# Rows of h turned by loads in quarters and DVE's 32x32 transpose, the router one slot later

## The chip, the cores and the metric

The kernel runs on one core of one Trainium2 chip. The metric is the device time of one execution in microseconds; lower is better. The core's engines are PE (matmul), DVE (elementwise, reductions), ACT (activations and copies), POOL (here index work and indirect DMAs) and SP (issues most DMAs). Each runs its own instructions in program order and meets the others at semaphores.

## The reference, cut to what matters

There are 2048 tokens (4 sequences of 512) of width 512. Two steps are computed, both in float32:

```python
x = x + 0.6 * sigmoid(si[:, :, None] + sj[:, None, :] + b) + 0.4 * layernorm(x)   # si, sj from ctx_512
h = layernorm(x)
shared = silu_mul(h @ shared_gate_up.T, 1408) @ shared_down.T * sigmoid(h @ shared_gate_vec.T)
# router: softmax(h @ gate_w.T) over 16 experts, the 4 largest, renormalised
sparse = sum over chosen experts e of silu_mul(h @ w_gu[e].T, 352) @ w_d[e].T * cw[:, e]
out = x + shared + sparse
```

Every matmul with h as an input sums over the 512 features of h. PE sums over partitions, so h must stand with features on the partitions, while layernorm leaves it with tokens there: each tile of h has to be turned.

## The kernel before, in words

**Tiling.** The tokens are 16 tiles of 128 (`TILES`), in 4 blocks of 4 tiles (`BLOCKS`, `GROUP`). The features are 4 chunks of 128 (`KC`). The 1408 inner columns of the shared network are 11 chunks (`SCH`), so the shared part has 44 slots (`SLOTS`), one per block and chunk. The hand-written loop `for s in range(SLOTS)` stands in the program of every engine; in this document "slot s" is iteration s, and T8 is the moment at which PE begins slot 8.

**Splitting.** Each float32 operand is kept as a high and a low part (fp32r), and `three()` makes a product from three matmuls (L1162 to L1164). ACT writes the high part, DVE subtracts to get the low one: weights by `shared_hi` (L430) and `shared_lo` (L723), h by `shared_ht_hi` (L439) and `shared_ht_lo` (L731), the activations by `shared_at_hi` (L452) and `shared_at_lo` (L745).

**One slot on PE.** `gate_or_up(s, 0)` (12 matmuls of 128x512), `gate_or_up(s, 1)` (12), `shared_down(s - 1)` (12). Between these, at fixed slots, stand the transposes of h for a later block, the router and small things:

- `BASE = {1: 0, 2: 4, 3: 8}`: the work that prepares block g is placed at slots `base + n`. At base+6 ACT makes the normalised rows of the block (`h_rows`, L415) in `hn_ring`, four buffers of 128x512. At base+7 SP stores them to `h_dram` (`store_h`, L341), from where the experts gather them later; at base+7 and base+8 PE turns them, four 128x128 transposes a tile (`transpose_rows`, L1173), all tiles through the single PSUM bank `ps_tr`; ACT and DVE copy and split each tile into `sht`.
- `ROUTER_AT = {0: 0, 1: 9, 2: 13, 3: 17}`: in that slot PE runs `router` (eight matmuls into `ps_tr`, L1181 and L1182); one slot later DVE copies the result to `lg_t` (`keep_router`, L759) and PE transposes it (`transpose_logits`, L1190), ahead of `shared_down`; in the next slot DVE adds the parts (`keep_logits`, L766 and L767). Since `transpose_rows` uses the same bank, at base+7 it waits for `logits_kept`.
- Block 0 is turned before slot 1 by PE, each tile in a bank of its own.

**DVE's chain.** From slot 19 to 32 DVE works out the routing in small steps (softmax, choice, counts, slot numbers, the walk over experts). After slot 28 POOL scatters 64 columns of slot numbers (L1396) and gathers rows of h (L1413) for the experts. SP waits at slot 34 for the walk and loads the first expert's weights.

**The expert part** follows slot 43 and is not touched by the change.

**SP's queue** is in program order too: in slot s it loads the weights of slot s + 4 (`load_chunk`, L322, after `shlo_done` of slot s + 1), then what else stands in that slot.

Of the kernel before, what the change touches and what calls it, by code (L numbers as in the profile page):

```python
# [7 lines left out]
F32 = mybir.dt.float32  # L8
# [56 lines left out]
ROUTER_AT = {0: 0, 1: 9, 2: 13, 3: 17}  # L65
COUNTS_AT = 21
# [4 lines left out]
def build(nc, x, ctx_t, w_ij, bias, gate_t, sh, gu, dn, out):  # L71
# [4 lines left out]
    with ExitStack() as ctx:  # L76
# [66 lines left out]


# [51 lines left out]
        hn_out = [sem(f"hn_out{q}") for q in range(GROUP)]  # L196
        pad_out = sem("pad_out")
# [73 lines left out]
        def ht_bank(t):  # L271

            return ps_tr if t >= GROUP else ps_gu[2] if t == GROUP - 1 else ps_sy[t]
# [36 lines left out]
        def _(sp):  # L310
# [76 lines left out]
        def _(act):  # L387
# [19 lines left out]
            def h_rows(t):  # L407
# [3 lines left out]
                else:  # L411
                    act.wait_ge(chains_done, t // GROUP)
                    act.wait_ge(ht_done, t - GROUP + 1)
# [19 lines left out]
            def shared_ht_hi(t):  # L433

                act.wait_ge(ht_done, t + 1)
                bank_of = ht_bank(t)
# [3 lines left out]
                                     bank_of[:, :].rearrange("p (k t) -> p k t", k=KC), ACT.Copy).then_inc(hthi_done, 1)  # L440
# [55 lines left out]
            for s in range(SLOTS):  # L496
# [22 lines left out]
                for g, base in BASE.items():  # L519
# [11 lines left out]
                    if s == base + 7:  # L531
                        shared_ht_hi(t)
                    if s == base + 8:
                        shared_ht_hi(t + 2)
                for b, first in ROUTER_AT.items():
# [5 lines left out]
                for g, base in BASE.items():  # L541
                    t = g * GROUP
                    if s == base + 7:
                        shared_ht_hi(t + 1)
                    if s == base + 8:
                        shared_ht_hi(t + 3)
# [70 lines left out]
        def _(dve):  # L617
# [108 lines left out]
            def shared_ht_lo(t):  # L726

                bank_of = ht_bank(t)
# [3 lines left out]
                                bank_of[:, :].rearrange("p (k t) -> p k t", k=KC),  # L732
                                sht[:, b % HT_SLOTS, 0, :, j * P:(j + 1) * P], ALU.subtract).then_inc(htlo_done, 1)

# [270 lines left out]
            for s in range(SLOTS):  # L1005
# [25 lines left out]
                if s == 19:  # L1031
                    softmax_start()
                if s == 20:
# [3 lines left out]
                if s == 21:  # L1037
                    make_mask()
                    combine()
                if s == 22:  # L1040
                    count_tiles()
                if s == 23:
                    count_before()
                if s == 24:
                    expert_tiles()
                    expert_starts()
                if s == 25:
                    slot_of_expert()
                    choice_numbers(range(1, 10))
                if s == 26:  # L1050
                    choice_numbers(range(10, E))
                    place(0)
                if s == 27:
                    place(1)
                    place(2)
                if s == 28:
                    place(3)
                    slot_numbers()
                if s == 29:
# [429 lines left out]
```

## Time and profile before

| | us |
|---|---|
| median of 3 runs | 914.5 (914.08 to 914.95) |
| the profiled execution | 912.35, of which its span 910.6 |
| PE busy | 881.0 (97% of the span) |
| PEld, DVE, ACT, POOL busy | 774.7, 463.1, 397.2, 294.6 |
| PE's granted clock | 0.996 (mean) |
| DMA moved | 122.37 MB, 134 GB/s |

The profile comes from one execution, 2.15 us under the median of the timed runs; its times are measured from the span's start. A PE row of 0.39 us overlaps the next row: what a matmul costs is the distance from its start to the next start. In brackets behind a row of the order of time stands how long the engine was idle before it, and what released it.

### The profile page before, as it was taken

To read this page: it belongs to the slowest core of one execution; us is meant where nothing else is said; L and a number is where in the kernel's file an instruction comes from. 1 tells how busy PE (TensorE), PEld (TensorE's weight loads), DVE (VectorE), ACT (ScalarE), POOL (GpSimd) and SP (SyncE) were. 2 spreads that over 40 slices of the span, in tenths; PEclk is the share of its full clock that TensorE was granted. 3 is DMA by queue.
4 is the path that set the end of the run, shared out by engine and by line. 5 is a ranking of instruction groups with operands and counts; after the bars stand their busy time and mean duration, and the time that the engine had idled before them with its cause. 6 is when DMAs were issued, how large, how long until landed. Compare 5 with 4: busy or idle time off the path is not lost.

```text
span 910.6 us, 19289 instructions
## 1 busy us (share of the span) xinstructions
PE 881.0 (97%) x4648; PEld 774.7 (85%) x4649; DVE 463.1 (51%) x955; ACT 397.2 (44%) x699; POOL 294.6 (32%) x374
## 2 busy tenths in 40 slices
PE   5999989999999999999999999999999999999994
PEld 3788868888888888888999999999999999999993
DVE  7877766447788654434533444435334444344221
ACT  4557464434333344424444454444444544445331
POOL 1000000000004776503444434444444444444442
PEclk9999999999999999999999999999999999999998
DMA  7732333422422273406756766667567666674442
GB/s 267 246 105 92 129 115 131 136 80 94 150 104 89 87 245 107 149 12 199 169 101 153 174 160 147 128 161 175 97 151 180 162 138 137 153 177 80 74 87 36
DMA packets 48356, 122.37 MB, mean 134 GB/s; under 512 B 8064, under 2 KB 8096, under 8 KB 48320
## 3 DMA queue, kind: packets, MB, share of 16 engines
q1 hardware_dynamic: 29440, 82.36, 26.8%
q0 software_dynamic: 18592, 39.04, 24.1%
q10 hardware_dynamic: 288, 0.52, 0.2%
q8 instruction: 17, 0.28, 0.1%
q14 instruction: 19, 0.16, 0.1%
HBM read 93.97 MB, written 27.94 MB: 134 GB/s over the span
## 4 chain that ended last, share of the span: by engine, by line
PE 92%; DVE 4%; DMA 1%; ACT 1%; issue 1%; POOL 0%; SPq 0%; ACTq 0%; POOLq 0%; DVEq 0%
PE ps_gu L1162 18%; PE ps_gu L1164 18%; PE ps_gu L1163 18%; PE ps_sy L1162 10%; PE ps_sy L1163 10%; PE ps_sy L1164 10%; PE ps_gu L1319 3%; PE ps_sy L1301 2%; PE ps_tr L1301 2%; DVE stats L630 1%; DMA acc_first<-in_x 1%; DVE wsh L723 1%; PE ps_tr L1173 1%; DMA out_rows<-y_ring,scatter_row 1%; ACT hn_ring L415 0%
## 5 line engine op out<-in xcount | busy, mean ns | idle before, releaser
L1162 PE MATMUL ps_gu<-weights,ht_hi 128*128 x576 | 198.1, 344 | 0.6 <-DVE act_buf L1105 0.6
L1163 PE MATMUL ps_gu<-weights,ht_hi 128*128 x576 | 186.3, 324 | 0.0
L1164 PE MATMUL ps_gu<-weights,ht_lo 128*128 x576 | 186.3, 323 | 0.0
L1430 POOL DMA_INDIRECT out_rows<-y_ring,scatter_row x72 | 114.3, 1588 | 210.6 <-ACT y_ring L569 147.0
L1099 DVE TENSOR_TENSOR at_lo<-ps_gu,at_hi 128x384 fp32r<-128x384 f32 x72 | 40.1, 557 | 265.1 <-ACT at_hi L557 265.1
L1396 POOL DMA_INDIRECT slot_rows<-payload,slot_i x64 | 69.9, 1092 | 275.5 <-DVE slot_i L902 252.2
L1162 PE MATMUL ps_gu<-sht,wsh 128*128 128x512 f32 (+1 forms) x360 | 139.8, 388 | 1.7 <-DVE sht L731 1.5
L1164 PE MATMUL ps_gu<-sht,wsh 128*128 128x512 f32 (+1 forms) x360 | 139.0, 386 | 0.0
L1163 PE MATMUL ps_gu<-sht,wsh 128*128 128x512 f32 (+1 forms) x360 | 138.9, 386 | 0.0
L569 ACT ACTIVATE y_ring<-ps_sy,scatter_row 128x512 f32<-128x512 f32 x72 | 49.5, 687 | 166.1 <-PE ps_sy L1164 107.7
L1162 PEld LDWEIGHTS ps_gu<-weights,ht_hi 128*128 128x128 f32 x576 | 108.7, 189 | 0.9 <-issue 0.9
L1163 PEld LDWEIGHTS ps_gu<-weights,ht_hi 128*128 128x128 f32 x576 | 108.7, 189 | 0.1
L1164 PEld LDWEIGHTS ps_gu<-weights,ht_lo 128*128 128x128 f32 x576 | 108.2, 188 | 0.0
L1413 POOL DMA_INDIRECT h_ring<-h_rows,gather_row x74 | 81.0, 1094 | 67.1 <-POOL gather_row L1409 60.4
L723 DVE TENSOR_TENSOR wsh<-sh_stage,wsh 128x512 fp32r<-128x512 f32 x132 | 85.3, 686 | 11.4 <-ACT wsh L430 11.1
L1162 PE MATMUL ps_sy<-weights,at_hi 128*128 (+1 forms) x216 | 85.6, 396 | 2.4 <-DVE at_lo L1099 1.6
L781 DVE TENSOR_TENSOR weights<-stage,weights 128x704 f32 (+5 forms) x112 | 85.0, 802 | 4.4 <-ACT weights L468 2.7
L1163 PE MATMUL ps_sy<-weights,at_hi 128*128 (+1 forms) x216 | 85.2, 394 | 0.0
L1164 PE MATMUL ps_sy<-weights,at_lo 128*128 (+1 forms) x216 | 85.0, 393 | 0.0
L430 ACT ACTIVATE wsh<-sh_stage 128x512 fp32r<-128x512 f32 x132 | 76.8, 622 | 16.9 <-PE ps_sy L1164 16.9
L1162 PEld LDWEIGHTS ps_gu<-sht,wsh 128*128 128x128 f32 x360 | 68.1, 189 | 15.5 <-DVE sht L731 2.3
L452 ACT ACTIVATE sat<-sact 128x512 fp32r<-128x512 f32 x44 | 27.8, 632 | 121.0 <-DVE sact L739 117.5
(190 smaller groups left out, 1417.3 us busy)
## 6 DMA issues: line engine op xcount, KB each, us to landing
sh_stage<-in_sh SPq DMA_DIRECT2D x44, 768.0 KB, 4.4
stage<-in_gu SPq DMA_DIRECT2D x64, 352.0 KB, 4.6
stage<-in_dn SPq DMA_DIRECT2D x32, 256.0 KB, 4.5
h_rows<-hn_ring SPq DMA_DIRECT2D x16, 256.0 KB, 6.3
out_rows<-acc_first SPq DMA_DIRECT2D x12, 256.0 KB, 2.1
stage<-in_dn SPq DMA_DIRECT2D x16, 192.0 KB, 4.3
acc_first<-in_x SPq DMA_DIRECT2D x2, 1024.0 KB, 10.1
h_ring<-h_rows,gather_row POOLq DMA_INDIRECT x74, 3.6
```

The lines of the kernel that those rows point to most:

```text
L430: nc.scalar.activation(wsh_part(s, part, 0), sh_stage[:, s % RING, part * H:(part + 1) * H], ACT.Copy).then_inc(shhi_done, 1)
L569: nc.scalar.activation(y_ring[:, b, :], ps_y[b][:, :], ACT.Copy, scale=scatter_row[:, b, 1:2].bitcast(F32)).then_inc(y_ready, 1)
L723: v.tensor_tensor(wsh_part(s, part, 1), sh_stage[:, s % RING, part * H:(part + 1) * H], wsh_part(s, part, 0), ALU.subtract).then_inc(shlo_ ...
L781: v.tensor_tensor(weights[0:rows, bass.ds(base + UNIT_W + off, width)], stage[0:rows, j, 0:width], weights[0:rows, bass.ds(base + off, wid ...
L1099: v.tensor_tensor(at_lo[:, :], ps_at[:, 0:len(DOWN) * P], at_hi[:, :], ALU.subtract).then_inc(eatlo_done, 1)
L1162: pe.matmul(dst, lhs_hi, rhs_hi, start=start, stop=False)
L1163: pe.matmul(dst, lhs_hi, rhs_lo, start=False, stop=False)
L1164: return pe.matmul(dst, lhs_lo, rhs_hi, start=False, stop=stop)
L1301: ins = pe.transpose(ps_ht[b % 2][:, k * P:(k + 1) * P], h_ring[:, b % 2, k * P:(k + 1) * P], ident[:, :])
L1396: pool.indirect_dma_start(slots_dram, bass.IndirectOffsetOnAxis(ap=slot_i[:, n:n + 1], axis=0), payload[:, n, :], None, bounds_check=SLOT_ ...
L1413: pool.indirect_dma_start(h_ring[:, b, :], None, h_dram, bass.IndirectOffsetOnAxis(ap=gather_row[:, b:b + 1], axis=0), bounds_check=TOKENS ...
L1430: pool.indirect_dma_start(out, bass.IndirectOffsetOnAxis(ap=scatter_row[:, b, 0:1], axis=0), y_ring[:, b, :], None, bounds_check=TOKENS + ...
```

## The change

For blocks 1 to 3, PE no longer turns h:

- SP stores the rows at base+6 and at base+7 loads each tile back from `h_dram` into the buffer it came from, as four DMAs of 64 KB (48 in all). Partitions 32i to 32i+31 then hold features 128i to 128i+127 of the tile's 128 tokens, in runs of 512 bytes.
- DVE transposes each tile with one instruction of 32x32 blocks (`turn`, 12 in all) into one of two buffers `ht_rows` in SBUF. It reads every fourth word (a step of 16 bytes), so partition p comes to hold features 4p to 4p+3. The weights are laid out to match on the host, and for block 0 PE reads `hn_ring` with the same step.
- The splitting of a tile (`shared_ht_hi`, `shared_ht_lo`) reads `ht_rows` in place of `ps_tr`, at base+8 and base+9 (before: base+7 and base+8).
- `router` of blocks 1 to 3, the copies of its result and the routing chain are one slot later. `transpose_logits` stands behind `shared_down` in its slot, where it stood ahead of it. The wait for `logits_kept` moves from `transpose_rows` to `router`.
- `WALK_AT` and `UNIT0_AT` stay.

```diff
-ROUTER_AT = {0: 0, 1: 9, 2: 13, 3: 17}
-COUNTS_AT = 21
+ROUTER_AT = {0: 0, 1: 10, 2: 14, 3: 18}
+COUNTS_AT = 22
...
+        ht_rows = sb("ht_rows", [P, 2, H], F32)
...
+        def turned_rows(t):
+
+            return ht_bank(t)[:, :] if t < GROUP else ht_rows[:, t % 2, :]
...
+            def load_quarters(t):
+
+                q = t % GROUP
+                sp.wait_ge(hn_out[q], (t // GROUP + 1) * 16)
+                for i in range(KC):
+                    src = h_dram[t * P:(t + 1) * P, i * P:(i + 1) * P].rearrange("(s r) f -> r s f", s=KC)
+                    sp.dma_start(hn_ring[i * P // KC:(i + 1) * P // KC, q, :].rearrange("r (s f) -> r s f", s=KC),
+                                 src).then_inc(quarters_in[q], 16)
...
+                    if s == base + 6:
+                        for t in range(g * GROUP, (g + 1) * GROUP):
+                            store_h(t)
                     if s == base + 7:
                         for t in range(g * GROUP, (g + 1) * GROUP):
-                            store_h(t)
+                            load_quarters(t)
...
+            def turn(t):
+
+                dve.wait_ge(quarters_in[t % GROUP], t // GROUP * KC * 16)
+                at_least(dve, htlo_done, t - 1)
+                v.transpose(ht_rows[:, t % 2, :].rearrange("p (m s r) -> p s m r", m=KC, s=KC),
+                            hn_ring[:, t % GROUP, :].rearrange("p (s f m) -> p s m f", s=KC, m=KC)).then_inc(turned, 1)
...
-                if s == 19:
+                if s == 20:
                     softmax_start()
...
                 gate_or_up(s, 0).then_inc(gate_done, 1)
-                for g, base in BASE.items():
-                    if s == base + 7:
-                        pe.wait_ge(logits_kept, g)
-                        transpose_rows(g * GROUP)
-                    if s == base + 8:
-                        transpose_rows(g * GROUP + 2)
...
                 for g, first in ROUTER_AT.items():
                     if s == first and g > 0:
                         router(g)
-                    if s == first + 1:
-                        transpose_logits(g)
...
                 shared_down(s - 1)
+                for g, first in ROUTER_AT.items():
+                    if s == first + 1:
+                        transpose_logits(g)
```

What the change moves, as the instruction lists of the two kernels show it (line numbers differ between the kernels by some 20 to 30; the names stand as `out<-in`).

PE in slot 7, before: first the gate, then a transpose group, the up part, another group, then the down part.

```order
L1162 MATMUL ps_gu2<-sht_63,wsh_62 128x512 [waits prod_done,shlo_done]
...
L1173 MATMUL ps_tr<-ident,hn_ring_49 128x128 [waits htlo_done,h_ready,logits_kept]
L1173 MATMUL ps_tr<-ident,hn_ring_49 128x128 x3
L1162 MATMUL ps_gu0<-sht_63,wsh_62 128x512 [waits silu_done,shlo_done]
...
L1173 MATMUL ps_tr<-ident,hn_ring_49 128x128 [waits htlo_done,h_ready]
L1173 MATMUL ps_tr<-ident,hn_ring_49 128x128 x3
L1162 MATMUL ps_sy0<-wsh_62,sat_67 128x512 [waits shlo_done,atlo_done]
```

PE in slot 7 and at the start of slot 8, now:

```order
L1192 MATMUL ps_gu2<-sht_63,wsh_62 128x512 [waits prod_done,shlo_done]
...
L1192 MATMUL ps_gu0<-sht_63,wsh_62 128x512 [waits silu_done,shlo_done]
...
L1192 MATMUL ps_sy0<-wsh_62,sat_67 128x512 [waits shlo_done,atlo_done]
...
L1192 MATMUL ps_gu1<-sht_63,wsh_62 128x512 [waits prod_done,shlo_done]
L1193 MATMUL ps_gu1<-sht_63,wsh_62 128x512
```

The two groups of four transposes are gone from the slot, and with them the wait for `logits_kept`.

DVE in slot 8, before (`shared_lo`, the statistics of block 3's x, then one `shared_ht_lo` ahead of the product and one behind it):

```order
L723 TENSOR_TENSOR wsh_62<-sh_stage_65,wsh_62 128x512 [waits shhi_done] x3
L630 BN_STATS stats<-acc_last_66 128x6 [waits x_in3] x4
...
L731 TENSOR_TENSOR sht_63<-ps_tr,sht_63 128x4x128 [waits hthi_done,dve_step]
L739 TENSOR_TENSOR sact_68<-sact_68,ps_gu2 128x512 [waits up_done,silu_done]
L745 TENSOR_TENSOR sat_67<-sact_68,sat_67 128x512 [waits athi_done]
L731 TENSOR_TENSOR sht_63<-ps_tr,sht_63 128x4x128 [waits hthi_done]
```

DVE in slot 8, now:

```order
L743 TENSOR_TENSOR wsh_62<-sh_stage_65,wsh_62 128x512 [waits shhi_done] x3
L650 BN_STATS stats<-acc_last_66 128x6 [waits x_in3] x4
...
L758 STREAM_TRANSPOSE ht_rows<-hn_ring_49 128x4x4x32 [waits htlo_done,quarters_in0,dve_step]
L758 STREAM_TRANSPOSE ht_rows<-hn_ring_49 128x4x4x32 [waits htlo_done,quarters_in1]
L765 TENSOR_TENSOR sact_68<-sact_68,ps_gu2 128x512 [waits up_done,silu_done]
L771 TENSOR_TENSOR sat_67<-sact_68,sat_67 128x512 [waits athi_done]
L750 TENSOR_TENSOR sht_63<-ht_rows,sht_63 128x4x128 [waits hthi_done] x2
```

Two transposes, each waiting for the loads of its tile, stand ahead of the product of the slot; both low parts stand behind it.

SP from slot 6 to slot 8, now (before, the four stores stood behind the `load_chunk` of slot 7, and no loads followed them):

```order
L350 DMA h_rows<-hn_ring_49 128x512 [waits h_ready] x4
L331 DMA sh_stage_65<-in_sh 128x1536 [waits shlo_done]
L358 DMA hn_ring_49<-h_rows 32x4x128 [waits hn_out0]
L358 DMA hn_ring_49<-h_rows 32x4x128 x3
...
L358 DMA hn_ring_49<-h_rows 32x4x128 [waits hn_out3]
L358 DMA hn_ring_49<-h_rows 32x4x128 x3
L331 DMA sh_stage_65<-in_sh 128x1536 [waits shlo_done] x3
```

Sixteen loads, each group of four behind the wait for its tile's store, now stand between the weight loads of slots 7 and 8.

## Rows read from the trace of the kernel before

**Rows 1.** Stretches: PE, PEld, DVE, ACT, POOL busy (instructions), clock, DMA share, GB/s.

```profile
35.00:410.00 375.00, 369.53 (x1659) 304.15 (x1659) 239.20 (x547) 163.89 (x280) 75.00 (x71) 1.00 0.36 121
410.00:905.00 495.00, 486.14 (x2880) 451.32 (x2879) 197.85 (x324) 218.74 (x392) 215.42 (x286) 1.00 0.62 139
```

**Rows 2.** PE in order of time, first matmul of eleven slots: start us, us.

```profile
35.05 0.39 PE L1162 MATMUL ps_gu<-sht,wsh 128*128 128x512 f32 x1
...
45.34 0.39 PE L1162 MATMUL ps_gu<-sht,wsh 128*128 128x512 f32 x1
...
53.50 0.39 PE L1162 MATMUL ps_gu<-sht,wsh 128*128 128x512 f32 x1
...
86.14 0.39 PE L1162 MATMUL ps_gu<-sht,wsh 128*128 128x512 f32 x1
...
104.39 0.39 PE L1162 MATMUL ps_gu<-sht,wsh 128*128 128x512 f32 x1
...
114.42 0.39 PE L1162 MATMUL ps_gu<-sht,wsh 128*128 128x512 f32 x1
...
124.50 0.39 PE L1162 MATMUL ps_gu<-sht,wsh 128*128 128x512 f32 x1
...
136.22 0.39 PE L1162 MATMUL ps_gu<-sht,wsh 128*128 128x512 f32 x1
...
155.34 0.39 PE L1162 MATMUL ps_gu<-sht,wsh 128*128 128x512 f32 x1
...
164.12 0.39 PE L1162 MATMUL ps_gu<-sht,wsh 128*128 128x512 f32 x1
...
182.34 0.39 PE L1162 MATMUL ps_gu<-sht,wsh 128*128 128x512 f32 x1
```

**Rows 3.** PE's order of time: the transposes it waited for.

```profile
42.10 0.46 PE L1190 MATMUL ps_tr<-ident,lg_t 64*128 64x64 f32 x4 [1.44 <-DVE lg_t L759]
...
121.27 0.46 PE L1190 MATMUL ps_tr<-ident,lg_t 64*128 64x64 f32 x4 [1.25 <-DVE lg_t L759]
...
129.75 0.66 PE L1173 MATMUL ps_tr<-ident,hn_ring 128*128 128x128 f32 x4 [2.37 <-DVE logits L767]
```

**Rows 4.** DVE's order of time: work of slots 8 to 11.

```profile
96.77 2.46 DVE L630 BATCH_NORM_STATS2 stats<-acc_last 128x6 f32<-128x512 f32 x4
...
104.06 1.89 DVE L723 TENSOR_TENSOR wsh<-sh_stage,wsh 128x512 fp32r<-128x512 f32 x3
...
105.87 0.17 DVE L712 TENSOR_SCALAR newton<-mv 128x8 f32<-128x8 f32 x1
...
108.56 0.17 DVE L687 TENSOR_SCALAR coef<-coef 128x4 f32<-128x4 f32 x1
...
111.49 0.69 DVE L745 TENSOR_TENSOR sat<-sact,sat 128x512 fp32r<-128x512 f32 x1 [0.70 <-ACT sat L452]
...
135.87 2.72 DVE L753 SCALAR_TENSOR_TENSOR acc_first<-ps_sy,sgate,acc_first 128x512 f32<-128x512 f32 x4
```

**Rows 5.** Groups by line and shape, DVE, 35 to 330 us.

```profile
L881 DVE TENSOR_TENSOR nth<-nth,mask 128x16 f32<-128x16 f32 x15 | 2.8, 189 | 0.5
...
L841 DVE TENSOR_TENSOR before<-before,count 128x16 f32<-128x16 f32 x15 | 2.6, 174 | 0.5
```

**Rows 6.** SP's order of time: the four stores of slot 7.

```profile
88.38 2.59 SPq L341 DMA_DIRECT2D h_rows<-hn_ring  x4
```

**Rows 7.** The page, DMA issues: KB each, median us to landing.

```profile
sh_stage<-in_sh SPq DMA_DIRECT2D x44, 768.0 KB, 4.4
...
h_rows<-hn_ring SPq DMA_DIRECT2D x16, 256.0 KB, 6.3
```

**Rows 8.** A stretch with full DMA engines (columns as in rows 1).

```profile
91.00:94.00 3.00, 3.00 (x17) 2.48 (x16) 1.59 (x3) 0.93 (x2) 0.00 (x0) 1.00 0.98 324
```

**Rows 9.** POOL's order of time: the third gather's row numbers.

```profile
406.74 0.18 POOL L1409 COPY gather_row<-slot_tab 128x1 int32<-128x1 int32 x1 [21.05 <-PE ps_tr L1301]
```

**Rows 10.** PE's order of time: the first transposes of block 0.

```profile
18.94 1.94 PE L1173 MATMUL ps_sy<-ident,hn_ring 128*128 128x128 f32 x8 [0.34 <-ACT hn_ring L415]
```

More of the change, by code:

```diff
@@ L196, in build @@
         hn_out = [sem(f"hn_out{q}") for q in range(GROUP)]
+        quarters_in = [sem(f"quarters_in{q}") for q in range(GROUP)]
+        turned = sem("turned")
         pad_out = sem("pad_out")
@@ L271, in ht_bank @@
         def ht_bank(t):
-            return ps_tr if t >= GROUP else ps_gu[2] if t == GROUP - 1 else ps_sy[t]
+            return ps_gu[2] if t == GROUP - 1 else ps_sy[t]
+        def turned_rows(t):
+            return ht_bank(t)[:, :] if t < GROUP else ht_rows[:, t % 2, :]
         def wsh_part(s, part, lo):
@@ L433, in shared_ht_hi @@
             def shared_ht_hi(t):
-                act.wait_ge(ht_done, t + 1)
-                bank_of = ht_bank(t)
+                if t < GROUP:
+                    act.wait_ge(ht_done, t + 1)
+                else:
+                    act.wait_ge(turned, t - GROUP + 1)
                 b, j = t // GROUP, t % GROUP
@@ L439, in shared_ht_hi @@
                 nc.scalar.activation(sht[:, b % HT_SLOTS, 0, :, j * P:(j + 1) * P],
[L440 removed]
+                                     turned_rows(t).rearrange("p (k t) -> p k t", k=KC), ACT.Copy).then_inc(hthi_done, 1)
             def shared_silu(s):
@@ L530, in _ @@
                         h_rows(t + 3)
-                    if s == base + 7:
+                    if s == base + 8:
                         shared_ht_hi(t)
-                    if s == base + 8:
+                        shared_ht_hi(t + 1)
+                    if s == base + 9:
                         shared_ht_hi(t + 2)
+                        shared_ht_hi(t + 3)
                 for b, first in ROUTER_AT.items():
@@ L1075, in _ @@
                     t = g * GROUP
-                    if s == base + 7:
-                        shared_ht_lo(t)
                     if s == base + 8:
-                        shared_ht_lo(t + 2)
+                        turn(t)
+                        turn(t + 1)
+                    if s == base + 9:
+                        turn(t + 2)
+                        turn(t + 3)
                 shared_product(s)
@@ L1083, in _ @@
                     t = g * GROUP
-                    if s == base + 7:
+                    if s == base + 8:
+                        shared_ht_lo(t)
                         shared_ht_lo(t + 1)
-                    if s == base + 8:
+                    if s == base + 9:
+                        shared_ht_lo(t + 2)
                         shared_ht_lo(t + 3)
@@ L1168, in transpose_rows @@
                 pe.wait_ge(h_ready, t + 1)
-                bank_of = ht_bank(t)
-                if t >= GROUP:
-                    pe.wait_ge(htlo_done, t)
+                rows = hn_ring[:, t, :].rearrange("p (q m) -> p m q", m=KC)
                 for k in range(KC):
-                    ins = pe.transpose(bank_of[:, k * P:(k + 1) * P], hn_ring[:, t % GROUP, k * P:(k + 1) * P], ident[:, :])
+                    ins = pe.transpose(ht_bank(t)[:, k * P:(k + 1) * P], rows[:, k, :], ident[:, :])
                 ins.then_inc(ht_done, 1)
@@ L1178, in router @@
                 pe.wait_ge(htlo_done, (b + 1) * GROUP)
+                at_least(pe, logits_kept, b)
                 pe.wait_ge(rwlo_done, 1)
@@ L1462 @@
     a = lambda v: np.asarray(v)
-    gate_up = a(L0_ffn_shared_gate_up).reshape(2, SCH, P, KC, P).transpose(1, 4, 0, 3, 2).reshape(SCH, P, 2 * H)
+    gate_up = a(L0_ffn_shared_gate_up).reshape(2, SCH, P, P, KC).transpose(1, 3, 0, 4, 2).reshape(SCH, P, 2 * H)
     down = a(L0_ffn_shared_down).T.reshape(SCH, P, H)
@@ L1475 @@
         "in_bias": np.broadcast_to(a(L0_xattn_b).reshape(1, 1), (P, 1)),
-        "in_gate_t": router.reshape(LOGITS, KC, P).transpose(2, 1, 0),
+        "in_gate_t": router.reshape(LOGITS, P, KC).transpose(1, 2, 0),
         "in_sh": np.concatenate([gate_up, down], axis=2).reshape(SI, SH_W),
```

45 lines of the change are left out of this document (16 added, 29 removed).

## The prediction, made before the changed kernel was run

> **What bounds the kernel now.** I read the busy time by stretch first. In the shared part PE is busy 369.5 of 375 us at full granted clock, in the expert part 486.1 of 495 [rows 1]. No other engine comes near. So time leaves this kernel only where PE's own list gets shorter or one of its few waits goes, and it comes back where PE is made to wait. Next I read PE's order of time slot by slot, by the distance between first matmuls. An undisturbed slot (slot 2, 45.34 to 53.50) takes 8.16 us for 36 matmuls, 0.227 us each, so gate and up are through 5.44 us into a slot and the down part takes the last 2.72. All that stands above 8.16 is what the change can touch in a slot [rows 2]. Last I read the waits behind PE's transposes: three, each ended by DVE [rows 3].
>
> **What goes from PE.** Slots 7 and 8 hold four transpose groups and take 18.25 us, 1.93 over two plain slots. Slots 15 and 16 take 18.22, 1.90 over. That is 0.48 a group. Slot 12 has two groups, 0.95 at that price. Slot 11 has two groups and the wait of 2.37 us for `logits_kept` and takes 11.72 us, 3.56 over [rows 2, 3]. Together 8.34 us, all of it on PE's path.
>
> **What moves on PE.** The transposes of the logits cost 0.62 where nobody waits (slot 14, 8.78 us). Slot 10 takes 10.08, 1.92 over, since PE waited 1.25 for DVE's copy into `lg_t`; slot 1 takes 10.29, 2.13 over, with a wait of 1.44 [rows 2, 3]. Behind the down part the same transposes come 2.72 us later than the longest of these waits needs, and in slot 1 the down part's own input is ready, since DVE writes it before it comes to the copy. I take back 1.30 and 1.51, together 2.81. The router itself only changes its slot. Sum so far: 8.34 + 2.81 = 11.15 us.
>
> **What comes to DVE.** Twelve `turn`. The trace has no such instruction. The nearest rows are the 128x512 operations, 0.63 to 0.69 us in a row (three in 1.89, four in 2.72) [rows 4], so 0.69 is the lower end. For the step of 16 bytes: the sums over `nth`, whose three operands of 16 elements all step by 64 bytes, take 189 ns, and the same operation on contiguous operands 174 [rows 5]. That is 15/16, or 0.94 ns an element; over 512 elements 0.48 us, so the upper end is 1.17. One of two operands steps here, and by less, so I take 0.85. Twelve of them are 10 us on an engine that is free half the time. On PE's path they cost nothing as long as three things are in time, all within slots 8 to 11, where DVE is fullest:
>
> - Slot 8: `shared_lo` ends at T8+1.6, the statistics at T8+4.4 (2.46 and the small ones behind them), two turns at 0.69 at T8+5.8. Then the product 0.69, ACT's rounding (DVE idles 0.70 for it), the low part 0.69 and two `shared_ht_lo`: T9+1.0 [rows 4].
> - Slot 9: `shared_lo` 1.9, the norm chain 2.9 (105.87 to 108.7), two turns, the product: T9+7.9. ACT now has two `shared_ht_hi` and two tanh ahead of its rounding, so that comes at T10+1.7, and the last `shared_ht_lo` of block 1 ends near T10+3.8. PE asks for it (`router(1)`) at T10+5.4: 1.6 us to spare.
> - Slot 11: behind x1's statistics the copy into `lg_t` ends near T11+7.4; PE asks at T11+8.2: 0.8 to spare. In slot 1 and for blocks 2 and 3 more is left, as no norm chain and statistics meet there.
>
> Each `turn` by which slots 8 and 9 get longer counts four times: at 0.85 that is 0.6 later, still in time, so I book 0; at 1.17 it is 1.9 later, and PE would wait 0.3 at the router and 1.1 in slot 11, 1.4 in all.
>
> The Trainium skill (VectorE: DVE Perf Modes, "The three transpose paths") gives 311 ns for DVE's transpose of 128x128 bf16; four times that is an estimate of 1.24 us for 128x512, which would put the sum some 1.7 us lower than mine. No row of this trace shows the instruction.
>
> **What comes to SP and the DMA engines.** Each block gets 16 loads of 64 KB between two weight loads. Issue: four stores of slot 7 took 2.59 us, 0.65 each [rows 6], so 16 take 10.4, from T7+2.2 to T7+12.6. The next weight load, due at T8+1.6, leaves at T8+4.4; its weights are wanted in slot 11, so it has two slots to spare. Landing: at a full queue the engines moved 324 GB/s [rows 8], so 1 MB takes 3.2 us at best; if a run of 512 bytes takes as long as one of 2048, four times that, 13. Ahead of it stands a weight load of 4.4 [rows 7]. So at worst the first half lands at T7+2.2+4.4+6.5 = T7+13.1, the second by T7+19.6. DVE wants the first turn at T8+4.4 = T7+12.6 and the third at T9+5.8 = T7+22.1. At worst DVE idles about 0.5 us in slot 8. In block 3 it comes to the first turn at T16+2 and may idle 3 us; `shared_at_lo` of slot 16 is wanted only at T17+5.4. I book 0. Moving the stores one slot earlier gives them the time that the loads wait for (6.3 us to landing [rows 7]).
>
> **What comes late elsewhere.** The routing chain ends 8.16 us later against PE's slots. POOL's third gather stood idle 21.05 us until PE took the first [rows 9]: about 12.9 remain, so the experts' rows are still there before PE. The walk ends in slot 33 and SP asks in slot 34. Both 0. `shared_ht_hi` of both tiles now waits on ACT ahead of its rounding; this is in the times above.
>
> **PE's reads in block 0.** The 16 transposes before slot 1 now read with a step of 16 bytes. The bounds: nothing, or twice their time. Eight of them took 1.94 us [rows 10]; the others run at 0.48 a group. Twice is 2.9 more. A step costs DVE 15 ns in 189; by that row I take a tenth of the bound, 0.3.
>
> **Sum.** -8.34 - 2.81 + 0.3 = -10.9 us. Against the profiled execution that is 912.35 - 10.9 = 901.5; it lay 2.15 under the median, so the median goes from 914.5 to **903.6**.
>
> **Rivals.**
>
> *The step of 16 bytes is dear.* Turns of 1.17 or more and doubled transposes of block 0: 1.4 + 2.9 come back, the gain is 6.9, the time 907.6. For it: DVE's budget in slots 8 to 11 has only 0.8 to 1.6 us to spare, and no row shows a 16-byte step. Against it: 64 bytes cost 0.94 ns an element for three operands. Beside it, the Trainium skill (SBUF — State Buffer, "Door 1: The DMA port swizzle") says that SBUF gives full rate where consecutive accesses fall into the same 16-byte line, that each crossing to a new line costs, and it puts the free step at four fp32; a step of four words is on that edge and takes a new line each time. Where the edge counts as crossed, the case is this one.
>
> *The 16 loads land one behind the other, slower than before.* Say each took 2 us, an assumption between the 0.65 of an issue and the 6.3 of a store's landing, and they did not overlap: the last tile would be there 32 us after T7+2.2, at T10+9.7; the turn, the splits and PE's router would follow, and PE, which asks at T10+5.4, would wait some 7 us in each of three blocks: 21.5 - 10.9 = 10.6 slower, 925.1. It decides from about 28.5 us on, where 3.6 a block are lost. Against it: four stores issued within 2.59 us landed 6.3 after their issue, together with a weight load, so DMAs overlap here [rows 6, 7].
>
> *The gain is taken back later, at the experts' start.* This needs the routing chain and POOL to end over 12.9 us later against PE's slots. The chain is moved by 8.16 and no step of it is added; then the time would be near 914.
>
> **How the numbers follow.** The sum as worked out has 0.66; the dear step 0.19; loads in series 0.07; gain taken back 0.03; anything else 0.05, most of it slower. What a measurement of this kernel can tell from no change is about 0.2%, 1.8 us. The first two are faster, with 0.03 of the rest 0.88; the gain taken back is the 0.03 of no change; the loads in series and 0.02 of the rest are the 0.09 of slower. The range goes from 902.6 (all 11.15 saved, and 0.7 of spread; the three runs lie 0.9 apart) to 909.5, past the dear step at 907.6.
>
> **What would show it.** Slots 7, 8, 12 and 16 at 8.16 us; slots 1, 11, 15 and 19, with the logits' transposes, at 8.8; slots 10, 14 and 18, with the router, at about 10.0; no PE wait behind the router's first matmul or L1190; DVE's transposes at 0.69 to 1.17; the quarters landed before DVE asks; block 0's transposes near 1.94. A PE wait at the router or at the logits' transposes released by DVE would show DVE as the new limit; one released by a DMA, the loads. The prediction is wrong if slots 8 to 11 still sum to over 38 us, or if the expert part gets longer.

## The result and the profile after

The changed kernel takes 902.22 us (median of 4 runs, 900.62 to 902.89), the kernel before beside it 914.29 (4 runs, 912.37 to 914.95): a ratio of 0.9871 with an interval of 0.9856 to 0.9886, 12.1 us less. The forecast was 903.6 with a range from 902.6 to 909.5, so the time lies 0.4 us below the range. On two more occasions the changed kernel took 902.88 beside 913.41, and 902.62 beside 914.67; the saving was 10.5 and 12.1.

| | before | after |
|---|---|---|
| median, us | 914.29 | 902.22 |
| profiled execution, its own time | 912.35 | 902.89 |
| its span | 910.6 | 900.1 |
| start of slot 1 | 35.05 | 35.95 |
| slot 1 to the first expert matmul | 375.18 | 364.02 |
| from there to the end of the span | 500.4 | 500.1 |

The start of slot 1 is already a warning: the profiled execution of the changed kernel began slot 1 0.9 us later, which hides some of the saving when one profile is held against the other. The two rows below it do not depend on the start.

**The two stretches**, from the view by windows (columns as in [rows 1]):

```profile
35.00:399.50 364.50, 364.18 (x1613) 300.14 (x1611) 250.05 (x564) 163.98 (x280) 74.88 (x71) 1.00 0.41 133
399.50:895.00 495.50, 487.36 (x2880) 452.32 (x2880) 198.11 (x324) 218.24 (x392) 215.61 (x286) 0.99 0.62 139
```

The shared part is 10.5 us shorter as the windows are cut, and PE is now idle in it for 0.3 us; in [rows 1] it was 5.5. The expert part is what it was.

**PE's first matmul of slots 7 to 12 and 14 to 15**, from PE's order of time (start, duration), against [rows 2]:

```profile
85.53 0.39 PE L1192 MATMUL ps_gu<-sht,wsh 128*128 128x512 f32 x1
93.69 0.39 PE L1192 MATMUL ps_gu<-sht,wsh 128*128 128x512 f32 x1
101.85 0.39 PE L1192 MATMUL ps_gu<-sht,wsh 128*128 128x512 f32 x1
110.01 0.39 PE L1192 MATMUL ps_gu<-sht,wsh 128*128 128x512 f32 x1
120.04 0.39 PE L1192 MATMUL ps_gu<-sht,wsh 128*128 128x512 f32 x1
128.29 0.46 PE L1219 MATMUL ps_tr<-ident,lg_t 64*128 64x64 f32 x4
128.68 0.50 PE L1192 MATMUL ps_gu<-sht,wsh 128*128 128x512 f32 x1
...
145.13 0.39 PE L1192 MATMUL ps_gu<-sht,wsh 128*128 128x512 f32 x1
155.16 0.39 PE L1192 MATMUL ps_gu<-sht,wsh 128*128 128x512 f32 x1
```

Slots 7, 8 and 9 take 8.16 us each, slot 10 with the router 10.03, slot 11 with the transposes of the logits 8.64, and 0.13 of these transposes shows in slot 12, which takes 8.29 (so does slot 16). Slots 8 to 11 together: 34.99 us, before 40.93. The transposes of the logits stand behind the down part and nobody waits for them.

**What PE still waits for** in the whole span, the four largest (line, releaser: total, times, longest), against the waits in [rows 3]:

```profile
PE ps_gu L1260 <- DMA ctx_sb<-in_ctx_t: 7.5, 1, 7.5
PE ps_gu L1192 <- DVE sht L750: 1.8, 1, 1.8
PE ps_sy L1192 <- DVE at_lo L1129: 1.6, 1, 1.6
PE ps_gu L1192 <- DVE act_buf L1135: 0.7, 1, 0.7
```

The first two lie ahead of slot 1 and the last two in the expert part; the kernel before has them too. Neither the router nor the logits stand there any more.

**DVE in slots 8 to 11**, its order of time (in brackets: idle before it, and what ended that), against [rows 4]:

```profile
98.08 2.06 DVE L758 STREAM_TRANSPOSE ht_rows<-hn_ring 128x512 f32<-128x512 f32 x2
100.08 0.63 DVE L765 TENSOR_TENSOR sact<-sact,ps_gu 128x512 f32<-128x512 f32 x1
101.41 0.69 DVE L771 TENSOR_TENSOR sat<-sact,sat 128x512 fp32r<-128x512 f32 x1 [0.70 <-ACT sat L476]
...
107.81 2.08 DVE L758 STREAM_TRANSPOSE ht_rows<-hn_ring 128x512 f32<-128x512 f32 x2
109.80 0.66 DVE L765 TENSOR_TENSOR sact<-sact,ps_gu 128x512 f32<-128x512 f32 x1
112.33 0.69 DVE L771 TENSOR_TENSOR sat<-sact,sat 128x512 fp32r<-128x512 f32 x1 [1.88 <-ACT sat L476]
112.94 1.29 DVE L750 TENSOR_TENSOR sht<-ht_rows,sht 128x512 fp32r<-128x512 f32 x2
...
125.99 0.68 DVE L785 COPY lg_t<-ps_tr 64x512 f32<-64x512 f32 x1
```

A turn takes 1.07 us (all twelve: 12.4 us). Slot 10 begins at 110.01. The last `shared_ht_lo` of block 1 is through at 114.2, 4.2 us into slot 10; 3.8 was forecast for a turn of 0.69 and 4.4 for one of 0.85, and PE asks at 5.4. From start to start two turns take 2.00 us: a DVE row, too, overlaps the next one by some 0.07 us. The copy into `lg_t` ends 6.6 us into slot 11; 7.4 was forecast for a turn of 0.69.

**The loads**, first from SP's order of time (SPq is its queue of DMA issues), then from the page's last part (count, KB, median us from issue to landing), against [rows 6, 7]:

```profile
87.77 7.56 SPq L358 DMA_DIRECT2D hn_ring<-h_rows  x16
```

```profile
h_rows<-hn_ring SPq DMA_DIRECT2D x16, 256.0 KB, 5.4
hn_ring<-h_rows SPq DMA_DIRECT2D x48, 64.0 KB, 2.8
```

Sixteen issues take 7.56 us, 0.47 each (forecast 0.65), and a quarter has landed 2.8 us after its issue. By these two numbers the last one of block 1 is there at about 98.1 (87.77 + 7.56 + 2.8), just as DVE, without waiting, begins the first turn.

**POOL's third gather**, against [rows 9]:

```profile
396.48 0.18 POOL L1428 COPY gather_row<-slot_tab 128x1 int32<-128x1 int32 x1 [12.00 <-PE ps_tr L1320]
```

12.0 us of its idle time remain; 12.9 were forecast.

### The profile page after: what moved, and what is told of

It reads as the page before. It is cut to its first block, busy times and chain, and to the rows that moved or that the text cites. A ratio compares the mean times of both kernels' runs of the same rounds, so it can differ in the third digit from the quotient of the medians.

```text
span 900.1 us, 19256 instructions
## 1 busy us (share of the span) xinstructions
PE 876.8 (97%) x4600; PEld 772.1 (86%) x4601; DVE 473.7 (53%) x967; ACT 397.1 (44%) x699; POOL 294.7 (33%) x374
## 4 chain that ended last, share of the span: by engine, by line
PE 95%; DVE 2%; DMA 1%; issue 0%; ACT 0%; POOL 0%; SPq 0%; ACTq 0%; POOLq 0%
PE ps_gu L1192 19%; PE ps_gu L1194 19%; PE ps_gu L1193 19%; PE ps_sy L1192 10%; PE ps_sy L1193 10%; PE ps_sy L1194 10%; PE ps_gu L1338 3%; PE ps_sy L1320 2%; PE ps_tr L1320 2%; DMA acc_first<-in_x 1%; DMA out_rows<-y_ring,scatter_row 1%; PE ps_tr L1211 0%; PE ps_tr L1210 0%; DVE stats L650 0%; DVE acc_first L671 0%
## 5 line engine op out<-in xcount | busy, mean ns | idle before, releaser
L1192 PEld LDWEIGHTS ps_gu<-sht,wsh 128*128 128x128 f32 x360 | 68.0, 189 | 15.5 <-DVE sht L750 1.9
L1194 PEld LDWEIGHTS ps_gu<-sht,wsh 128*128 128x128 f32 x360 | 68.1, 189 | 13.3
```

What stands on the lines that cost most here:

```text
L1192: pe.matmul(dst, lhs_hi, rhs_hi, start=start, stop=False)
L1194: return pe.matmul(dst, lhs_lo, rhs_hi, start=False, stop=stop)
```

## The experiments

In all of them "the slots" means the time from the first matmul of slot 1 to the first expert matmul, since what lies ahead of slot 1 differs between executions of the same kernel (last group).

### The two parts of the sum, apart

**logits_ahead**: the changed kernel, with the transposes of the logits back ahead of the down part.

```diff
+                    if s == first + 1:
+                        transpose_logits(g)
                 if s == COUNTS_AT:
                     pe.wait_ge(logits_kept, BLOCKS)
                     count_tokens()
                 shared_down(s - 1)
-                for g, first in ROUTER_AT.items():
-                    if s == first + 1:
-                        transpose_logits(g)
```

> The changed kernel with the transposes of the logits ahead of the down part again, as they were before. Theory (their place saves the waits for DVE's copy): slot 1 waits 1.4 us again, slot 11 about 1.2, since the copy ends 6.6 us into the slot and PE asks at 5.4, slots 15 and 19 nothing: 2.6 us slower than the changed kernel, gain against before 8.5. Rival (the place does not matter, since the router's shift by a slot had already removed the waits): within 0.5 us of the changed kernel.

Measured: the slots take 366.71 us, 2.7 more than in the changed kernel; the time was 904.31 (0.9904 of before, 0.989 to 0.992), 1.4 over the changed kernel beside it. PE's waits have the line for `lg_t` again:

```profile
PE ps_tr L1219 <- DVE lg_t L785: 2.5, 2, 1.4
```

The slots confirm the term of 2.81. The time moved by less than the slots. For the profiled execution (903.13 beside 903.04) the start explains it: slot 1 began at 34.51, 2.1 us ahead of the changed kernel's profile in the same session. For the other executions it is not shown.

**before_logits_behind**: the kernel before with the change's move alone, the transposes of the logits behind the down part.

> The kernel before with this one edit: the transposes of the logits stand behind the down part of their slot. Theory (two waits of 1.44 and 1.25 us and nothing else go): 2.8 us faster than before, 911.5. Rival (the wait of 2.37 in slot 11 for the kept logits grows by what slot 10 gives, since DVE's work there ends when ACT lets it): 1.5 us faster, 912.8, with a wait of about 3.6 in slot 11.

Measured: 911.83 (11 runs), 0.998 of before (0.9971 to 0.9989), 1.6 us less than the 913.41 beside it: the number of the rival, not the 2.8 of the theory. The slots take 374.05, 1.1 less than in the first profile. Slot 1 falls to 8.65 and slot 10 to 8.64, as they should, but slot 11 grows from 11.72 to 13.5. There PE waits for `logits` as before:

```profile
PE ps_tr L1173 <- DVE logits L767: 2.4, 1, 2.4
```

The wait is as long as in [rows 3], where the rival wanted 3.6, and the slot still 1.8 longer: the rival's mechanism is not what happened. The granted clock fell to 0.50 for 3.4 us behind the wait. Held against the two profiles of before that have the same stretch (376.75 and 376.79, below), the move saves 2.7 us in the slots, the theory's size. Why the time fell by only 1.6 is not shown. This was the first sign that slot 11's price in the kernel before is more than its wait.

### What the step of 16 bytes costs

**block0_plain**: PE's transposes of block 0 read neighbouring words, `"p (q m) -> p m q"` made `"p (m q) -> p m q"`, so the columns of h are in another order than the weights' rows and the results are others.

> The changed kernel in which PE's 16 transposes of block 0 read neighbouring words, as before, and not every fourth; block 0's features then stand in an order that the weights do not match, so its results are other numbers. Theory (a step of 16 bytes costs PE next to nothing): within 0.3 us of the changed kernel, transposes of equal length at equal clock. Rival (a step of 16 bytes doubles them): 2.9 us faster than the changed kernel.

Measured: 901.16, the slots 364.03. Eight transposes of block 0 ahead of slot 1 in one row, strided in `logits_ahead` (1.95) and plain here:

```profile
18.55 1.94 PE L1201 MATMUL ps_sy<-ident,hn_ring 128*128 128x128 f32 x8 [0.31 <-ACT hn_ring L437]
...
26.90 0.63 PE L1201 MATMUL ps_sy<-ident,hn_ring 128*128 128x128 f32 x4
```

```profile
26.76 0.72 PE L1201 MATMUL ps_sy<-ident,hn_ring 128*128 128x128 f32 x4 [0.15 <-ACT hn_ring L437]
```

(the last row is the strided one, of `logits_ahead`). The eight cost the same. Four in a row cost 0.63 plain and 0.72 strided, so all sixteen at most 0.4 us, and from the start of one such group to the next it is 0.71 both ways. The bound of 2.9 is out. The time is 1.7 us under the 902.88 of the changed kernel beside it, where 0.3 was expected. The slots and the expert part (500.3 us) do not have it; the profiled execution began slot 1 at 34.64, 2.0 ahead of the one beside it, and with the step it began at 34.51 and 34.69 in `logits_ahead` and `after_look`. So an early start needs no plain reads, and the intervals of the two ratios (0.9862 to 0.9892 here, 0.9872 to 0.9902 in `after_again`) overlap.

**turn_plain**: DVE's transposes read neighbouring words, `"p (s f m) -> p s m f"` made `"p (s m f) -> p s m f"`; here, too, h reaches the shared part and the router in another order.

> The changed kernel in which DVE's transposes read neighbouring words and not every fourth; the features of blocks 1 to 3 then stand in an order that the weights do not match, so their results are other numbers. Theory (the step of 16 bytes is what makes a transpose 1.08 us): it takes 0.69 us, and the time stays, since PE waits for none of them. Rival (a transpose of 128x512 takes 1.08 us whatever it reads): still 1.04 to 1.10 us. Under neither does the total move by more than 0.5 us.

```profile
L758 DVE STREAM_TRANSPOSE ht_rows<-hn_ring 128x512 f32<-128x512 f32 x12 | 7.8, 689 | 0.1
```

A turn takes 0.69 us instead of 1.07, and the slots 364.02, to the hundredth what they were. The step of four words thus costs DVE 0.38 us in 512 elements, and PE nothing. The time itself was 916.83 (1.0031 of before): with other logits the experts got other numbers of rows, and the group of expert matmuls that counts 576 in the changed kernel counts 592 here. That "the time stays" failed for this reason, which I had not thought of; what the run says of the turn it says in the slots.

### How much DVE and the loads could have grown

**turn_plus1** and **turn_plus3**: one or three maxima over 128x512 (rows of 0.67 us, results unused) ahead of every turn, so that one turn costs 1.75 or 3.1 us by its rows.

```diff
+                for i in range(1):
+                    v.tensor_reduce(spare[:, i, t:t + 1], hn_ring[:, t % GROUP, :], AX_X, ALU.max)
                 v.transpose(ht_rows[:, t % 2, :].rearrange("p (m s r) -> p s m r", m=KC, s=KC),
```

> The changed kernel with one more DVE operation of 128x512 (a maximum over a tile's row, stored nowhere of use) ahead of each turn: some 0.6 to 0.7 us more in each of 12 turns, so a turn costs 1.7 in all. Theory (DVE's budget of slots 8 to 11 has room for 1.2 us before the router of block 1 and four turns count in it): 4 x 0.65 - 1.2 = 1.4 us of wait for PE at the router in slot 10, up to 1 more in slot 11, little in blocks 2 and 3: 1.4 to 3 us slower than the changed kernel. Rival (DVE's idle time elsewhere takes it all): no PE wait, within 0.5 us.

> The same with three such operations ahead of each turn: 2.0 us more, a turn costs 3.0 in all. Theory (beyond the room, each microsecond of a turn counts four times for block 1 and nearly so for block 2): 4 x 2.0 - 1.2 = 6.8 us of wait in block 1, 4 to 7 in block 2, 1 to 4 in block 3, which gives up all that the change brought: 12 to 17 us slower than the changed kernel, slower than before. Rival (two turns stand in each of two slots and only the later pair counts for PE): half of it, 5 to 8 us slower than the changed kernel.

Measured: with one more, the slots take 366.47 (2.4 more, slot 10 11.29 and slot 14 11.15) and PE waits 1.8 us in two places for `sht`. With three, 377.35 (13.3 more, slot 10 17.51, slot 14 15.87, slot 18 10.01), 916.52 us in all.

```profile
PE ps_tr L1213 <- DVE sht L751: 1.8, 2, 1.0
```

```profile
PE ps_tr L1213 <- DVE sht L751: 9.8, 2, 5.7
```

(first `turn_plus1`, then `turn_plus3`.) So the margin that I saw is real, and gone at a turn 0.7 us longer than it is. DVE in slot 9 of `turn_plus1`, its order of time:

```profile
109.17 0.69 DVE L760 TENSOR_REDUCE spare<-hn_ring 128x1 f32<-128x512 f32 x1
...
112.32 0.66 DVE L768 TENSOR_TENSOR sact<-sact,ps_gu 128x512 f32<-128x512 f32 x1
114.85 0.69 DVE L774 TENSOR_TENSOR sat<-sact,sat 128x512 fp32r<-128x512 f32 x1 [1.88 <-ACT sat L477]
```

From start to start two turns with their maxima take 3.15 us there, 1.16 more than the 1.99 of the changed kernel, or 0.58 a turn. Ahead of slot 10 the growth counted four times: against slot 1, the last `shared_ht_lo` of block 1 ends 2.31 us later, which is 4 x 0.58, and PE, with 1.2 us to spare, waits 1.0. In `turn_plus3` it ends 7.07 later, 4 x 1.77, and PE waits 5.7. DVE's waits for ACT (0.70 and 1.88) stayed as long as they were and took nothing of it. Block 3 felt nothing even at 3.1. In `turn_plus3` the slots grew by 13.3 us and PE's two waits are 9.8; beside each of them the granted clock was 0.50 for a while, and slots 10 and 14 are 1.7 us longer than the waits make them.

The time of `turn_plus1` was 902.92, about that of the changed kernel, although its slots are 2.4 longer: its expert part was 2.3 shorter, which the experiments with a pad below explain.

**loads_late**: `if s == base + 7:` made `if s == base + 8:`, the quarters loaded one slot later.

> The changed kernel with the 16 loads in quarters of each block one slot later, at base+8, where DVE wants the first of them. Theory (issued in 7.6 us from about T8+1.9 and landed 2.8 after issue, so the first tile is there at T8+6.5, the fourth at T8+12.3, and DVE stands still at the turn for 2 us in slot 8 and 4 us in slot 12 and 16 with its product behind it): the router of block 1 asks at T10+5.4 and has 1.2 us to spare, so PE waits about 1 us in block 1, nothing in block 3: 0 to 2 us slower than the changed kernel. Rival (a DVE that stands still at a load holds up the weights' low parts of the next slot, and PE with them): waits of PE at each block, 5 us or more slower.

Measured: 910.75 (0.9961 of before, 0.9946 to 0.9976), the slots 373.87, 9.85 more: slot 10 14.29, slot 13 9.78, slot 14 13.98.

```profile
118.42 0.80 PE L1210 MATMUL ps_tr<-sht,rw_both 128*128 128x512 f32 x1 [2.68 <-DVE sht L750]
```

```profile
118.00:121.00 3.00, 2.58 (x6) 2.10 (x7) 2.92 (x6) 3.00 (x5) 0.00 (x0) 0.50 0.00 0
```

DVE's wait for the first load of block 1, in slot 8:

```profile
101.93 1.08 DVE L758 STREAM_TRANSPOSE ht_rows<-hn_ring 128x512 f32<-128x512 f32 x1 [3.75 <-issue]
```

I had expected 0 to 2 us. The size is that of the rival, 5 and more. The path is the theory's, with a longer stop of DVE: 3.9 us in slot 8 (with 0.19 ahead of the second turn), where 2 was expected, puts the last low part of h 4.0 us later, and PE, with 1.2 us to spare, waits 2.7 for it at the router; in block 2 DVE stops for 6.4 and PE waits 2.1 at the router and 1.3 for the activations (`sat`) in slot 13. In block 3 DVE stops for 6.5 us and PE does not wait, where the rival wanted a wait. A load is not slow, but the place of the 16 issues has no slot to spare. The row of the view by windows shows where the rest of the time went: the slots grew by 9.8, but PE's waits there sum to only 6.1. Behind the wait of 2.7 us the granted clock was 0.50, which is 1.2 GHz, and six matmuls took the 2.6 us left of the window, 0.43 each instead of 0.227. Behind the wait of 2.1 us it fell to 0.50 a second time.

### What slot 11 costs in the kernel before

The time had fallen 1.2 us further than the sum said, and `before_logits_behind` had a dearer slot 11. So the kernel before was profiled three more times, unchanged, and the changed kernel once.

> The kernel before, unchanged, for one more profile. Its single profile so far, with a span of 910.6 us, lies low among 50 spans of it (909.8 to 913.9, medians 911.3 to 912.5). Theory S (the start varies): slot 1 begins anywhere from 35 to 37 us, slots 1 to 43 last 375.2 us and the expert part 500.4 us each time. Theory W (the waits vary): slots 1 to 43 last longer than 375.2 in the longer executions, which the changed kernel, with no such waits, can't show; then the change saves more than the first profile tells.

> The kernel before, unchanged, once more: theory S has all the difference between spans in the beginning of slot 1, theory W in slots 1 to 43.

> The kernel before, unchanged, a third time: theory S has all the difference between spans in the beginning of slot 1, theory W in slots 1 to 43.

> The changed kernel, one more profile. Slots 1 to 43 last 364.0 us as in the three so far; slot 1 begins between 35.9 and 36.7 in those. Theory S: it can also begin at 35, as before's did.

| profile | slot 1 begins | slot 11 | the slots | span |
|---|---|---|---|---|
| before, first | 35.05 | 11.72 | 375.18 | 910.6 |
| before_look1 | 36.28 | 11.71 | 374.87 | 911.5 |
| before_look2 | 36.23 | 13.28 | 376.75 | 913.1 |
| before_look3 | 34.36 | 13.28 | 376.79 | 911.8 |
| after, first | 35.95 | 8.64 | 364.02 | 900.1 |
| after_again | 36.64 | 8.64 | 364.02 | 901.3 |
| after_third | 36.05 | 8.64 | 364.05 | 900.3 |
| after_look | 34.69 | 8.64 | 364.06 | 899.0 |

Both theories hold in part: the start of slot 1 varies, in both kernels, and the slots vary, in the kernel before alone. In the three later executions of before the first expert matmul comes 0.9, 2.8 and 0.9 us later than in the first one, and their times are 1.2, 3.0 and 1.5 us longer: these two things are most of what makes one execution of before longer than another.

PE's wait for `logits` is 2.4 us in all four of before. In two of them the slot costs 1.56 us more. The view by windows shows why, first in `before_look2` and then, for the same stretch, in the first profile:

```profile
128.00:131.00 3.00, 0.64 (x4) 0.21 (x3) 2.69 (x8) 0.60 (x1) 0.00 (x0) 1.00 0.93 217
131.00:134.00 3.00, 3.00 (x12) 2.43 (x13) 0.69 (x1) 0.70 (x2) 0.00 (x0) 0.65 0.97 365
134.00:137.00 3.00, 3.00 (x14) 2.44 (x13) 0.69 (x1) 0.26 (x1) 0.00 (x0) 0.79 0.08 30
```

```profile
131.00:134.00 3.00, 3.00 (x17) 2.49 (x16) 1.38 (x2) 0.14 (x2) 0.00 (x0) 1.00 0.69 266
134.00:137.00 3.00, 3.00 (x15) 2.45 (x14) 2.34 (x4) 2.74 (x5) 0.00 (x0) 1.00 0.00 1
```

The granted clock falls to a mean of 0.65 and 0.79 there, in the first profile it stays at 1.00. In PE's order of time the matmuls follow each other at twice the distance for 3.4 us:

```profile
128.17 0.39 PE L1164 MATMUL ps_gu<-sht,wsh 128*128 128x512 f32 x1
130.92 0.66 PE L1173 MATMUL ps_tr<-ident,hn_ring 128*128 128x128 f32 x4 [2.37 <-DVE logits L767]
...
132.71 0.63 PE L1163 MATMUL ps_gu<-sht,wsh 128*128 128x512 f32 x1
133.14 0.63 PE L1164 MATMUL ps_gu<-sht,wsh 128*128 128x512 f32 x1
133.57 0.63 PE L1162 MATMUL ps_gu<-sht,wsh 128*128 128x512 f32 x1
```

0.43 us from one to the next instead of 0.227, some eight times: 1.6 us. The changed kernel has no wait in the slots, and its slots took 364.02 to 364.06 in all four profiles. In the slots of all the profiles here PE waits ten times for 2.1 us or longer, and seven times the granted clock fell to 0.50 beside the wait; beside waits of 0.8 to 1.5 us it stayed at 1.00. What decides between 11.7 and 13.3 in one and the same kernel is open.

### The place of the arena

**pad64**, **pad96**: an unused buffer of 64 or 96 bytes a partition ahead of `arena`, in which the experts' weights and `ht_hi` lie (and the shared part's buffers); **before_pad64** is the same in the kernel before. `turn_plus1` had led there, since its `spare` moved the arena by 64 bytes.

```diff
+        pad = sb("pad", [P, 16], F32)
         arena = sb("arena", [P, arena_bytes // 4], F32)
```

> The changed kernel with an unused buffer of 64 bytes a partition ahead of the large one in which weights, h and activations lie; nothing computes with it. In the two kernels with extra DVE work the expert part was 2.3 us shorter than in all others, and both have this large buffer at 96 bytes behind a multiple of 128, where the others have it at 32. Theory (it is the place in SBUF): the expert part goes from 500.3 to about 498.0 us, slots 1 to 43 stay, 2.3 us faster than the changed kernel. Rival (it was the extra DVE work or its place in the program): no difference over 0.3 us.

> The same with 96 bytes, so that the large buffer begins at a multiple of 128. If only the multiple of 64 counts (32 or 96 behind is no difference between them, so that can't be), this tells whether being at a multiple of 128 is as good as 96 behind one: theory of place says at least as good, expert part 498.0 us or less; the rival says 500.3.

> The kernel before with an unused buffer of 64 bytes at the same point. It has the large buffer at 32 behind a multiple of 128 as well. Theory of place: expert part from 500.4 to about 498.1 us, 2.3 us faster than before, 911.8, and so nothing in the difference between the two kernels comes from their places in SBUF. Rival: no difference over 0.3 us.

| kernel | arena starts, past a multiple of 128 | time | ratio | expert part |
|---|---|---|---|---|
| after_third | 32 | 902.62 | 0.987 (0.9852 to 0.9889) | 500.2 |
| pad64 | 96 | 900.51 | 0.9841 (0.9824 to 0.9858) | 497.7 |
| pad96 | 0 | 905.76 | 0.9897 (0.9877 to 0.9917) | 502.8 |
| before_pad64 | 96 | 911.02 | 0.9967 (0.9956 to 0.9979) | 498.2 |

The slots stayed at 364.0 to 364.1 (375.4 before). The difference is in the expert part, 6.70 us a tile where the arena starts 96 past, 6.77 at 0, and 6.69 and 6.78 in turn at 32, over 72 tiles. It sits in the matmuls of gate and up, from the view of one tile, `ht_hi` (minimum, median and maximum in ns), first `pad96` and then `pad64`:

```profile
L1193 PE MATMUL ps_gu<-weights,ht_hi x576: 318/327/426, 400.9 to 884.4; 128*128 x192
```

```profile
L1193 PE MATMUL ps_gu<-weights,ht_hi x576: 318/323/424, 400.3 to 878.9; 128*128 x192
```

From the start of one matmul to the start of the next, those of gate and up sum to 288.9 us in `pad64` and 294.4 in `pad96`, which is all of the difference.

`pad64` came out as its theory said, 2.4 us less in the expert part. `pad96` did as neither side said: 498.0 or 500.3 was expected, 502.8 measured. `before_pad64` lost 2.2 us in the expert part, as expected, but 3.65 in its time; the further 1.4 are not explained. `pad64` is the fastest version of all. The changed kernel takes `ht_rows` in ahead of the arena and moves it by 4096 bytes, a multiple of 128, so this effect has no part in the change itself. Why the place matters is not shown.

### The changed kernel again

> The changed kernel once more, in five rounds, to measure the 12.1 us that the medians gave against the 10.9 that were forecast. Theory 1 (the sum is right in its slots and the rest is the spread of single executions at the start and outside the span): gain 10.9 to 11.5 us, about 903.2 beside a before of 914.4, and a profile whose slots 1 to 43 last 364.0 us again. Theory 2 (the change saves a further microsecond that the sum has no term for): gain 12 or more, and some stretch outside slots 1 to 43 shorter than before by about 1 us.

> The changed kernel again, beside the kernels with a pad, on the same chip: 902 to 903 us, the expert part (first expert matmul to the end of the span) 500.1 to 500.6 us.

Their times stand at the head of the section on the result, their slots in the table above. The slots were 364.02 and 364.05. The gain in time was 10.5 in the first of them, less than either theory had, and 12.1 in the second; theory 2 wanted a stretch outside the slots to be shorter by a microsecond, and the profiles show none: the expert part is 500.1 to 500.6 us in both kernels, and slot 1 begins no earlier in the changed one.

## Why the prediction was nearly right, and where it failed

- **Six transpose groups and slot 11, 8.34.** Right for the first profile: slots 7 and 8 fell to 8.16, slots 12 and 16 to 8.29 with the end of the logits' transposes, and the slots as a whole by 11.16 against a forecast of 11.15.
- **The failing step** is the term of 3.56 us for slot 11 [rows 2, 3], taken from one profile as if the slot cost that in every execution. In two of four profiles of before it costs 5.12, since PE ran 3.4 us at a lower granted clock behind its wait. Over the four the slot costs 4.34 on the mean and the slots save 11.9. From that came the range's lower end, "all 11.15 saved, and 0.7 of spread"; where an execution of before has the dearer slot, the saving is 12.7. The time came out 1.4 us under 903.6. By these numbers 0.8 of that is slot 11, 0.3 the term for block 0 and 0.2 the kernel before, which measured 914.29 in place of 914.5. That the executions timed on that day had the dear slot half of the time, as the four profiles had, is not shown.
- **The shift of 2.15 us between profile and median.** It was treated as belonging to the measurement. The table shows two things that differ from execution to execution instead: slot 11, and the start of slot 1 (34.4 to 36.3 before, 34.7 to 36.6 changed). The first profile of before was on the lower side in both. The first of them goes away with the change, so a shift that holds it must not be added in full; how much of the 2.15 it was, no run shows.
- **The logits' transposes, 2.81.** Right; 2.7 by `logits_ahead`.
- **The turn.** Taken as 0.85 between 0.69 and 1.17, measured 1.07. The step of 16 bytes costs 0.75 ns an element and DVE was nearer to the dear end. It cost PE nothing, where the forecast's own rule makes 0.7 us of waiting in slot 11 (7.4 and 4 x 0.38, against 8.2). "Each counts four times" was right, by `turn_plus1`; too dark were the ends that it was added to (the last low part at T10+4.2, where 3.8 and 4 x 0.38 make 5.3), in part since the forecast summed the lengths of DVE's rows, which overlap: two turns take 2.00 us and not 2.14. The 1.4 at 1.17 also adds the wait at the router (0.3) to that in slot 11 (1.1), though the first already moves PE's slot 11 later: in its own terms it is 1.1. The Trainium skill (VectorE: DVE Perf Modes, "The three transpose paths") led to an estimate of 1.24; the measurement is 1.07. By the forecast's rule 1.24 would have cost 2.0, not the 1.7 that it gave.
- **Block 0's reads, 0.3.** At most 0.4, and within what the runs can tell, 0. The Trainium skill (SBUF — State Buffer, "Door 1: The DMA port swizzle") puts the free step at four fp32. On DVE the rows disagree: the same transpose took 1.07 at that step and 0.69 at step one. On PE they agree nearly.
- **The loads.** Booked at 0 and cost 0. "At worst DVE idles 0.5 us" held: DVE waited for no load. That they have no slot to spare, `loads_late` shows.
- **Rivals.** The dear step was true of DVE and had no price on PE. Loads in series: the sixteen landed about 10 us after the first issue, not 32. The gain taken back at the experts' start: POOL kept 12.0 us.

## What to carry to other kernels

A wait of the bottleneck engine can cost more than its length, since PE's clock may be lower behind it: here a wait of 2.4 us made slot 11 2.6 or 4.2 us longer (3.56 or 5.12, less 0.95 for its two transpose groups). So profile the kernel that is to be changed more than once before booking a wait's removal, and find what differs between its executions, in place of adding the gap between a profile and the median. And in a change that adds or moves buffers, compare the long matmul groups' median duration before and after: their place alone was worth 5 us here.

## What was not expected of the hardware

- After an idle time of 2.4 us PE ran on at a granted clock of 1.00 in two executions and at 0.50 for 3.4 us in two others of the same kernel; after 2.7 us in `loads_late` at 0.50.
- The start of an allocation, modulo 128 bytes a partition, changes the median of 352-column matmuls between 322 and 327 ns and the kernel by 2.1 to 5.3 us.
- DVE's transpose of 128x512 fp32 takes 0.69 us, and 1.07 at a source step of 16 bytes; PE's transposes hardly feel this step.
- Ahead of slot 1 the matmuls of the microseconds 24 to 30 run in some executions at half the pace; the windows of the changed kernel's first profile show it in the granted clock:

```profile
24.00:26.00 2.00, 2.00 (x11) 2.00 (x11) 1.65 (x11) 0.00 (x0) 0.00 (x0) 0.50 0.00 0
```

The start of slot 1 goes with it. In the eight profiles of the two kernels PE has 16 or 17 matmuls in the microseconds 28 to 30 where slot 1 begins at 34.4 to 35.1, and 10 to 13 where it begins at 36.0 to 36.6; here the changed kernel's first profile, then `after_look`:

```profile
28.00:30.00 2.00, 2.00 (x11) 2.00 (x10) 0.69 (x1) 1.49 (x4) 1.55 (x3) 0.50 1.17 307
28.00:30.00 2.00, 1.96 (x17) 1.75 (x16) 1.49 (x4) 2.00 (x5) 1.87 (x3) 1.00 1.06 269
```

What decides this, and slot 11's slow stretch, was not found.
